# Full four-pass scores for the first batch, two weights on another queue, and a reordered norm and ranking, in a cross-attention and expert kernel

### Which function is being tuned?

```python
x = x + xattn(k=ctx, v=ctx, q=layernorm(x))      # x (4, 256, 128), ctx (4, 1601, 128)
x = x + ffn(layernorm(x))

# xattn: one head, D = 128
kp = k @ Wk.T ; vp = v @ Wv.T + bv ; qp = q @ Wq.T + bq
probs = softmax(qp @ kp.T / sqrt(128))
return (probs @ vp) @ Wo.T + bo

# ffn: 4 experts, F = 512, the 2 best of a softmax over (x @ router_w + router_b), renormalised
h = silu(x @ w1[e]) * (x @ w3[e])
return sum over e of gate[e] * (h @ w2[e])
```

### What does the change do?

The scores of batch 0 become plain fp32 products, from whole (not split) copies of q and of the transposed context, kept in buffers that are used later for other things; the low halves of batch 0 go. Wq and Wk are loaded on the sync queue behind the first rows of x, and the bias of q is a product of its own, later. Three filler products stand behind the Wq Wk product; GpSimd splits the first context only once the first rows are normalised. The third and fourth groups of context transposes stand behind the first half of the first scores. The statistics and the norm of batch 1 stand ahead in VectorE's order. In the expert stage, the norm of batch 2 stands ahead of most of the ranking, the second ranking is cut into pieces between units, other units' low halves are on VectorE, and at the end the last unit's input products stand ahead of two output products.

```diff
-    LOW_ON_DVE = (11, 12, 30, 31)
+    LOW_ON_DVE = (13, 14, 30, 31)
+    KEEP_WARM = 3
...
+        ctxT_whole = [t[:, :, :].rearrange("p n d -> p (n d)") for t in (x2, x_bias)]
+        q_whole = xn2[:, :, :].rearrange("p n d -> p (n d)")
...
-                15: [("gates", 1)], 20: [("outT", 0), ("outT", 1)], UNITS: [("outT", 2), ("outT", 3)]}
+                17: [("gates", 1)], 20: [("outT", 0), ("outT", 1)], UNITS: [("outT", 2), ("outT", 3)]}
...
             sp.dma_start(xs[:, 0], xv[:, 0]).then_inc(x0_loaded, 16)
+            sp.dma_start(wq_sb[:, :], wq).then_inc(wqk_loaded, 16)
+            sp.dma_start(wk_sb[:, :], wk).then_inc(wqk_loaded, 16)
             load_ctx(0)
...
+                pool.wait_ge(scored, 2 * NJ)
...
+            pool.wait_ge(xn1_ready, NJ)
             context_high(0)
             context_low(0)
...
-                if n == 11:
+                if n == 13:
                     gate_exp(1)
...
-            act.dma_start(bq_sb[:, :], bq.rearrange("(p o) -> p o", o=1)).then_inc(wqk_loaded, 16)
-            act.dma_start(wq_sb[:, :], wq).then_inc(wqk_loaded, 16)
-            act.dma_start(wk_sb[:, :], wk).then_inc(wqk_loaded, 16)
             nc.scalar.preload_act_table(ACT.Exp)
+            act.dma_start(bq_sb[:, :], bq.rearrange("(p o) -> p o", o=1)).then_inc(bq_loaded, 16)
...
             ln1_stats(0)
             ln1(0)
-            ctxT_low(0, 0)
-            q_low(0)
-            for g in range(1, NG):
-                ctxT_low(0, g)
-
+            ln1_stats(1)
             maxima(0)
-            ln1_stats(1)
+            ln1(1)
             ctxT_low(1, 0)
-            ln1(1)
             ctxT_low(1, 1)
             maxima(1)
...
             take_logits(1)
+            shift_logits(0)
+            ln2(B - 2)
+            compare_logits(0)
             rank_experts(0)
-            ln2(B - 2)
...
                 if n == 8:
                     take_logits(3)
+                if n == 11:
+                    shift_logits(1)
+                if n == 12:
+                    compare_logits(1)
+                if n == 13:
                     rank_experts(1)
-                if n == 13:
+                if n == 16:
                     make_gates(1)
...
+                if b == 0:
+                    if KPAD > KC:
+                        pe.wait_ge(pad_ready, 1)
+                    for c0, c1 in pieces:
+                        if j == 0:
+                            pe.wait_ge(act_took, takes(ctx_slot(b, (min(c1, KC) - 1) // BANK), "A"))
+                        ins = nc.tensor.matmul(score_columns(c0, c1), q_whole[:, q], whole_columns(c0, c1),
+                                               start=True, stop=True)
+                    ins.then_inc(scored, 1)
+                    return
...
-            pe.wait_ge(wqk_loaded, 48)
...
+            pe.wait_ge(wqk_loaded, 32)
+            nc.tensor.matmul(bank(("qk_w",))[:, 0:D], wq_sb[:, :], wk_sb[:, :], start=True, stop=True).then_inc(filled, 1)
+            for _ in range(KEEP_WARM):
+                nc.tensor.matmul(scores[:, 0:P], probs[:, 0, 0:P], probs[:, 0, 0:P], start=True, stop=True)
...
             fill_xn1T(0)
             fill_ctxT(0, 0)
+            pe.wait_ge(bq_loaded, 16)
+            open_slot(("q_bias",))
+            nc.tensor.matmul(bank(("q_bias",))[:, 0:1], wk_sb[:, :], bq_sb[:, :], start=True, stop=True).then_inc(filled, 1)
             fill_q(0)
-            for g in range(1, NG):
-                fill_ctxT(0, g)
+            fill_ctxT(0, 1)
...
             score(0, 0)
+            fill_ctxT(0, 2)
+            fill_ctxT(0, 3)
             score(0, 1)
             fill_ctxT(1, 0)
             fill_ctxT(1, 1)
             fill_woT()
+            fill_xn1T(1)
             score(1, 0)
-            fill_xn1T(1)
+            fill_q(1)
             score(1, 1)
-            fill_q(1)
...
-            for n in range(2, UNITS):
+            for n in range(2, UNITS - 1):
                 expert_a(n)
                 expert_b(n)
-                if n >= 3:
+                if n >= 3 and n < UNITS - 2:
                     (expert_out if n - 2 < UNITS - FC else last_expert_out)(n - 2)
...
+            expert_a(UNITS - 1)
+            expert_b(UNITS - 1)
+            last_expert_out(UNITS - 4)
+            last_expert_out(UNITS - 3)
             last_expert_out(UNITS - 2)
             last_expert_out(UNITS - 1)
```

More of the change, by code:

```diff
@@ L156, in xattn_moe_program, with whole_columns @@
         y_sb = x_sb
+        ctxT_whole = [t[:, :, :].rearrange("p n d -> p (n d)") for t in (x2, x_bias)]
+        q_whole = xn2[:, :, :].rearrange("p n d -> p (n d)")
+        def whole_columns(lo, hi):
+            part = lo // SPLIT_A
+            return ctxT_whole[part][:, lo - part * SPLIT_A:hi - part * SPLIT_A]
         scores = ps("scores", 2048)
@@ L166, in xattn_moe_program @@
         x0_loaded, x_loaded = sem("x0_loaded"), sem("x_loaded")
+        bq_loaded = sem("bq_loaded")
         wqk_loaded, wvo_loaded, small_loaded = sem("wqk_loaded"), sem("wvo_loaded"), sem("small_loaded")
@@ L174, in xattn_moe_program @@
         consts_ready = sem("consts_ready")
+        pad_ready = sem("pad_ready")
         pool_step = sem("pool_step")
@@ L183, in xattn_moe_program @@
         pv_done = sem("pv_done")
+        q_rounded, q_split = sem("q_rounded"), sem("q_split")
         pc_copied = sem("pc_copied")
@@ L195, in xattn_moe_program @@
         dve_step = sem("dve_step")
-        READERS = {"qk_w": "A", "woT": "A", "vo_w": "A", "out_bias": "A", "xn1T": "A", "q": "AD", "ctxT": "AD",
+        READERS = {"qk_w": "A", "q_bias": "A", "woT": "A", "vo_w": "A", "out_bias": "A", "xn1T": "A", "q": "Q", "ctxT_whole": "A", "ctxT": "AD",
                    "probsT": "A", "probsT_split": "AD", "attn": "D", "xn2T": "AD", "logits": "D", "gates": "A",
@@ L207, in score_columns, with ctx_slot @@
             return scores[:, lo + move:hi + move]
+        def ctx_slot(b, g):
+            return ("ctxT" if b else "ctxT_whole", b, g)
         def probs_slot(t, g):
             return ("probsT_split" if g < SPLIT_G else "probsT", t, g)
-        slots = [("qk_w",), ("xn1T", 0), ("ctxT", 0, 0), ("q", 0)] + [("ctxT", 0, g) for g in range(1, NG)]
+        slots = [("qk_w",), ("xn1T", 0), ctx_slot(0, 0), ("q_bias",), ("q", 0)] + [ctx_slot(0, g) for g in range(1, NG)]
         slots += [("ctxT", 1, 0), ("ctxT", 1, 1), ("woT",), ("xn1T", 1), ("q", 1), ("vo_w",), ("ctxT", 1, 2), ("ctxT", 1, 3),
@@ L461, in take_q @@
                 s = ("q", b)
+                if b == 0:
+                    act.wait_ge(act_took, takes(("q_bias",), "A"))
                 take(s)
-                nc.scalar.activation(q_hi[:, b % 2, :], bank(s)[:, 0:S], ACT.Identity,
-                                     bias=q_bias[:, 0:1]).then_inc(act_took, 1)
+                nc.scalar.activation(q_hi[:, b % 2, :] if b else q_whole, bank(s)[:, 0:S], ACT.Identity,
+                                     bias=q_bias[:, 0:1]).then_inc(q_rounded, 1)
             def take_ctxT(b, g):
-                s = ("ctxT", b, g)
+                s = ctx_slot(b, g)
                 take(s)
                 lo, hi = 4 * g * P, min(4 * (g + 1) * P, KC)
-                copy(ctxT_hi[:, b % 2, lo:hi], bank(s)[:, 0:hi - lo], s)
+                copy(ctxT_hi[:, b % 2, lo:hi] if b else whole_columns(lo, hi), bank(s)[:, 0:hi - lo], s)
             def take_probsT(t, g):
@@ L513, in weight_high @@
                 nc.scalar.activation(w_hi[:, e, which, :], w_raw[:, k % RAW, :], ACT.Copy).then_inc(wh_ready, 1)
-            act.dma_start(bq_sb[:, :], bq.rearrange("(p o) -> p o", o=1)).then_inc(wqk_loaded, 16)
-            act.dma_start(wq_sb[:, :], wq).then_inc(wqk_loaded, 16)
-            act.dma_start(wk_sb[:, :], wk).then_inc(wqk_loaded, 16)
             nc.scalar.preload_act_table(ACT.Exp)
+            act.dma_start(bq_sb[:, :], bq.rearrange("(p o) -> p o", o=1)).then_inc(bq_loaded, 16)
             take(("qk_w",))
-            qk = bank(("qk_w",))
-            nc.scalar.activation(q_bias[:, :], qk[:, D:D + 1], ACT.Copy, scale=SCALE)
-            nc.scalar.activation(qk_w[:, :], qk[:, 0:D], ACT.Copy, scale=SCALE).then_inc(act_took, 1)
+            nc.scalar.activation(qk_w[:, :], bank(("qk_w",))[:, 0:D], ACT.Copy, scale=SCALE).then_inc(act_took, 1)
             def take_weights(s, dst):
@@ L528, in _ @@
             take_ctxT(0, 0)
+            take(("q_bias",))
+            nc.scalar.activation(q_bias[:, :], bank(("q_bias",))[:, 0:1], ACT.Copy, scale=SCALE).then_inc(act_took, 1)
             take_q(0)
@@ L695, in q_low @@
             def q_low(b):
-                s = ("q", b)
-                dve.wait_ge(act_took, takes(s, "A"))
-                nc.vector.scalar_tensor_tensor(q_lo[:, b % 2, :], bank(s)[:, 0:S], q_bias[:, 0:1],
+                dve.wait_ge(q_rounded, b + 1)
+                nc.vector.scalar_tensor_tensor(q_lo[:, b % 2, :], bank(("q", b))[:, 0:S], q_bias[:, 0:1],
```

(38 more changed lines are left out.)

### What does the profiler show before the change?

One profiled execution on the slowest core, in us unless ns is written; L12 is line 12 of the kernel. 1 busy time (PEld: TensorE's weight loads), 2 busy tenths in 40 slices (PEclk: granted clock), 3 DMA queues, 4 the chain that ended last, 5 costly groups with the idle time before them and its releaser, 6 DMA issues.

```text
span 152.8 us, 2386 instructions
## 1 busy us (share of the span) xinstructions
PE 142.4 (93%) x789; PEld 120.5 (79%) x789; DVE 99.3 (65%) x225; ACT 89.7 (59%) x183; POOL 78.7 (52%) x72
## 2 busy tenths in 40 slices
PE   7897889999999999999979999989999999999981
PEld 7776768899999989998958887856868888787861
DVE  2458978767787585833968555977663946263773
ACT  3163698788578855788224777463565365665540
POOL 2830147036927580964783556339276566556700
PEclk9999999999999999999999999999999999999999
DMA  5989800003100400050000371000007002000002
GB/s 130 363 206 386 256 0 4 0 0 93 53 0 0 132 9 0 0 137 4 0 0 0 122 270 28 2 0 0 0 4 275 0 0 73 0 0 0 0 0 69
DMA packets 7509, 10.00 MB, mean 65 GB/s; under 512 B 1189, under 2 KB 5066, under 8 KB 7242
## 3 DMA queue, kind: packets, MB, share of 16 engines
q1 hardware_dynamic: 7066, 9.73, 19.2%
q10 hardware_dynamic: 432, 0.13, 0.4%
HBM read 9.31 MB, written 0.54 MB: 65 GB/s over the span
## 4 chain that ended last, share of the span: by engine, by line
PE 71%; DVE 13%; issue 7%; ACT 4%; POOL 4%; POOLq 0%; DVEq 0%; ACTq 0%
PE scores L950 8%; PE scores L952 8%; PE scores L951 8%; PE acc L950 6%; PE acc L952 6%; PE acc L951 6%; PE transit L986 5%; PE acc L1033 4%; PE scores L1006 3%; PE scores L1011 3%; PE scores L1007 3%; DVE row_max L663 2%; PE transit L977 2%; DVE xn L646 2%; POOL probsT_lo L430 2%
## 5 line engine op out<-in xcount | busy, mean ns | idle before, releaser
L430 POOL TENSOR_TENSOR probsT_lo<-probs,probsT_hi 128x512 fp32r<-128x512 f32 x19 | 24.1, 1269 | 19.8 <-ACT probsT_hi L589 19.8
L950 PE MATMUL scores<-xn2T_hi,w_hi 128*128 128x512 f32 x64 | 26.2, 410 | 0.0
L951 PE MATMUL scores<-xn2T_lo,w_hi 128*128 128x512 f32 x64 | 25.3, 395 | 0.0
L952 PE MATMUL scores<-xn2T_hi,w_lo 128*128 128x512 f32 x64 | 25.3, 395 | 0.0
L868 DVE TENSOR_TENSOR probs<-scores,probs 128x512 f32<-128x512 f32 x20 | 13.8, 689 | 16.1 <-ACT probs L583 10.3
L589 ACT ACTIVATE probsT_hi<-probs 128x512 fp32r<-128x512 f32 x20 | 12.7, 634 | 19.6 <-DVE probs L868 19.6
L583 ACT ACTIVATE probs<-scores 128x512 f32<-128x512 f32 x31 | 18.1, 587 | 1.4 <-PE scores L952 1.4
L348 POOL TENSOR_TENSOR rstd<-var_eps,neg_half 128x2 f32<-128x2 f32 x8 | 5.7, 711 | 22.7 <-DVE var_eps L641 22.6
L430 POOL TENSOR_TENSOR probsT_lo<-ctx_sb,probsT_hi 128x512 fp32r<-128x512 f32 x9 | 11.7, 1297 | 10.7 <-ACT probsT_hi L589 10.7
L663 DVE TENSOR_REDUCE row_max<-scores 128x1 f32<-128x1024 f32 (+1 forms) x16 | 15.6, 987 | 2.0 <-PE scores L1011 1.6
L487 ACT ACTIVATE probs<-scores,neg_max 128x1024 f32<-128x1024 f32 (+1 forms) x16 | 14.8, 929 | 1.8 <-DVE neg_max L667 1.8
(11 more groups left out here) (168 smaller groups left out, 345.3 us busy)
## 6 DMA issues: line engine op xcount, KB each, us to landing
w_raw<-in_L_ffn_w_dram SPq DMA_DIRECT2D x12, 256.0 KB, 3.0
ctx_sb<-gates_scratch SPq DMA_DIRECT2D x2, 1024.0 KB, 4.4
ctx_sb<-in_ctx_dram SPq DMA_DIRECT2D x6, 256.0 KB, 3.3
ctx_sb<-in_ctx_dram SPq DMA_DIRECT2D x3, 512.0 KB, 6.3
out_dram<-x_sb SPq DMA_DIRECT2D x4, 128.0 KB, 1.9
x_sb<-in_x_dram SPq DMA_DIRECT2D x1, 384.0 KB, 5.3
ctx_sb<-in_ctx_dram SPq DMA_DIRECT2D x4, 32.5 KB
x_sb<-in_x_dram SPq DMA_DIRECT2D x1, 128.0 KB, 2.5
```

The source lines that it names most:

```text
L430: nc.gpsimd.tensor_tensor(h_lo[:, n % 3, :], h_f[n % 3], h_hi[:, n % 3, :].bitcast(F32), ALU.subtract).then_inc(hl_done, 1)
L950: nc.tensor.matmul(dst, lhs_hi, rhs_hi, start=first, stop=False)
L951: nc.tensor.matmul(dst, lhs_hi, rhs_lo, start=False, stop=False)
L952: return nc.tensor.matmul(dst, lhs_lo, rhs_hi, start=False, stop=last)
```

### How fast was the old version?

| | |
|---|---|
| median of 3 runs | 154.56 us (154.27 to 155.04) |
| the profiled execution: time / span | 154.55 us / 152.8 us |
| TensorE busy (PE) | 142.4 us, 93% of the span |
| VectorE busy (DVE) | 99.3 us, 65% |
| ScalarE busy (ACT) | 89.7 us, 59% |
| GpSimd busy (POOL) | 78.7 us, 52% |
| PE busy in 0 to 32 us | 27.5 us |
| PE busy in 60 to 80 / 100 to 120 us | 18.94 / 18.97 us |

### What happened to the run time?

About level: a run takes 0.49% more time than it did.

| | before | changed |
|---|---|---|
| median of 20 runs | 154.37 us (152.66 to 155.04) | 154.80 us (154.32 to 155.54) |
| ratio, 95% interval | | 1.0049 (1.0027 to 1.0071) |
| profiled execution: time / span | 154.55 / 152.8 us | 154.79 / 153.0 us |
| PE / DVE / ACT / POOL busy | 142.4 / 99.3 / 89.7 / 78.7 us | 142.6 / 95.0 / 89.0 / 78.4 us |

The change made the kernel about half a per cent slower. The runs of both kernels fall on two levels: of these 20 runs of before 17 lie from 154.1 to 155.0 us and three from 152.7 to 153.3, of the changed kernel 12 from 154.3 to 154.9 and eight from 155.2 to 155.5.

What follows compares the result with a forecast made beforehand. TensorE, busy 93% of the span, was taken to bound nearly all of the kernel, with the chain before the first softmax. Terms 0.5 + 0.1 + 1.0 + 0.6 = 2.2 us less gave 152.4 us, range 151.0 to 153.7.

Steps and rivals of the forecast that it cites:

- 0.6 at the start: Start: 0.5 kept of 1.5 us won, after longer products and later copies, plus 0.1 for fillers speeding q's product.
- 1.0 from the norm of batch 2: Middle: starting batch 2's norm once its reciprocal root is ready removes about 1.0 of TensorE's 1.1 us wait.
- 0.6 in the expert units: Expert stage: ranking in pieces, with other units on VectorE, wins back 0.6 us.
- nothing at the end: End of the kernel: TensorE's work stays the same, so 0 was counted.
- two waits of TensorE: Expert stage: waits for GpSimd's low half, 0.7 us together, follow the one-piece second ranking; 0.6 counted back.
- TensorE, because it is busy 93% of the span, sets the end: Nearly all the kernel: TensorE's gaps, and the chain before the first softmax, set the end.
- The first norm: Start: batch 0's normalised rows took 1.45 us beside GpSimd's cast, 0.61 later; holding GpSimd back gives up to 0.8.
- the full products: Start: 512 columns take about 0.85 us against 0.69 for three passes, with 1.0 more in all.
- The low halves they avoid: Start: batch 0's scores no longer wait 0.70 us for the low half.
- The way to a slower end that the prediction named: Full products and fillers lengthen the start by 1.5 us, moved ranking only shifts waits: 155.4 us; chance of slower 0.06.

Runs made afterwards that it cites:

- the second ranking alone: Kernel before with the second ranking in pieces, its gates and exponent moved, low halves of units 13 and 14 on VectorE: 154.19 us, ratio 1.0041.

### Why was the prediction wrong?

The prediction said 152.4 us, with 2.2 us won: 0.6 at the start, 1.0 from the norm of batch 2, 0.6 in the expert units, nothing at the end. Measured was 154.80 us against 154.37, ratio 1.0049 (1.0027 to 1.0071). In the two profiled executions the account is 0.33 won at the start, nothing kept in the middle, 0.61 lost in the units: 0.28 us slower, against 0.26 read at the product of unit 30 and 0.2 in the span.

**The main cause: the units lose 0.61 us, where 0.6 of gain was counted.** The prediction took two waits of TensorE, 0.7 us together, as the price of ranking the second half in one piece, and counted most of it as won. The pieces did win: the larger wait, 0.56 us at unit 9, went (the other, 0.16 at 111.50 us, lies 12 us behind that ranking), and VectorE's product of unit 13, counted from that of unit 2, came 1.38 us earlier than before. But the low halves that VectorE makes moved from units 11 and 12 to units 13 and 14. Unit 13 then has a low half and the last ranking piece, and unit 14 a low half and the combination of an expert, all ahead of the next product in VectorE's order. From the product of unit 13 to that of unit 15 it took 6.21 us, where it had taken 3.92. TensorE then waited 1.05 us for GpSimd's low half of unit 15, ahead of which GpSimd itself had been idle 3.98 us, so the late product is the cause and not a busy GpSimd. With this part of the change alone in the kernel before, the same stretch, from the product of unit 2 to that of unit 30, lost 0.63 us. With the low halves moved to units 12 and 13 in the changed kernel, it took 63.10 us against 63.70, which is the 63.09 of before; that kernel's median of 154.65 us shows little of it, as its runs spread over a microsecond. The failed step: a wait on the busiest engine was priced without adding up, unit by unit, what VectorE has to do between two products.

**The middle: 1.0 counted, nothing kept.** Putting the norm of batch 2 ahead of the ranking did remove TensorE's wait of 1.1 us. With that part alone TensorE ran 1.26 us ahead, but VectorE's product of unit 2 started only 0.02 us earlier, and TensorE had lost its lead by the router product of batch 3, where it waited 0.6 us for a VectorE result. That kernel took 153.84 us, ratio 0.9972 (0.9921 to 1.0023). The interval is too wide to rule the gain out by itself; the start times of its units do. The step that failed is that TensorE, because it is busy 93% of the span, sets the end, so that its gaps are time: from unit 2 to about unit 8 the pace is set by the loop of ScalarE's SiLU and high half and VectorE's product, 2.4 us a unit while weights are still split, against 2.1 us of TensorE's work. Making the gates after the product of unit 2 instead of ahead of it, where VectorE waits 1.73 us for GpSimd's exponent, started that product 1.1 us earlier and gained nothing: the gates, the residual and the statistics of batch 3 then filled VectorE up to unit 3, and one addition among them took 0.87 us longer beside a GpSimd low half. Which order would turn the lead into time stays open; it was not tried.

**The start: 0.6 counted, 0.33 found in this pair of profiles, out of two large terms that were not foreseen.** The first norm did fall from 1.45 us to 0.6, as counted, but the full products cost more than counted: 1.98 us for 1024 columns instead of the 1.71 worked out from a product of 256 columns. The larger price is the order: the transposes for the second half of the scores stand behind the first half, so its copies (0.72) and products (1.21) follow in series and the second maximum starts at 12.66. With the fillers and the new queue but the old scores, the two maxima ran back to back from 10.37. That kernel reached the first transposes of batch 2 at 25.00 us against 26.76 with the full scores, and took 152.63 us. So the full scores, with the new order of transposes and norms that came with them, cost up to 1.76 us. Some 0.2 of that can be the moment at which TensorE's instructions got short, since the first context transposes started 0.23 us apart, at 5.95 and 6.18. The low halves they avoid were cheaper than they look: TensorE's waits for them came to 0.2 us before.

What pays for them is the other large term. In the profile of before TensorE's instructions had about twice their later length up to about 10 us. In another profiled run of the same start the short lengths came by 4.7 us, and its first transposes of batch 2 stood at 25.26 us instead of 27.09. The runs of before lie on two levels about 1.5 us apart, 154.4 and 152.9 us, which fits these two starts, though no execution of before itself was profiled on the faster level. In the four profiles that have the changed start the short lengths came between about 4.9 and 7.2 us, and the first transposes of batch 2 stood at 26.55, 26.76, 26.87 and 27.43. So against the slower start of before the new one gains 0.54, 0.33 and 0.22 us in three profiles and loses 0.34 in the fourth: the 0.33 is one draw of these. Against the faster start it loses 26.76 - 25.26 = 1.50, and no run of the changed kernel comes near the faster level of before: its fastest took 154.32 us. The way to a slower end that the prediction named, full products and fillers that lengthen the start by 1.5 us, is thus what is seen against the faster start, and not against the slower one. That the changed kernel's own two levels, 154.7 and 155.4 us, come from the same spread of its start is likely but not shown.

**The end: nothing counted, nothing found.** The last unit's products moved ahead, and with the rankings put back, the lead over before was 0.51 us at unit 2, 0.49 at unit 30 and 0.5 in the span.

### What carries over to other kernels?

Where one engine is busy nine tenths of the time, closing a gap on it can still be worth nothing, as here, if another engine's in-order chain sets the pace of the stage: compare the start times of that chain's own instructions, unit by unit, before counting a gap as time. Work moved out of one unit has to land in another, so add up each unit's instructions on the engine that carries them, ahead of the next product. And compare starts at the same speed of TensorE: what a change of the start costs or wins can be hidden by when its instructions get short, and the two have to be measured apart, over more than one profile.

### What did the runs show of the hardware?

TensorE's instructions were about twice as long at the start, for a time that differs between executions of the same start, while the profile's granted clock reads 1.00 in that stretch too. The chain of the kernel before has four context transposes at

```profile
7.25 0.85 PE acc L977 x4
```

or 0.21 each, and the timeline of the kernel with the second ranking alone, whose start has the same instructions, has them at 0.60 with their overlapping ends (0.11 from one to the next), its 16 warm-up instructions having taken 3.65 us instead of 3.78:

```profile
1.03 3.65 PE L1107 MATMUL acc<-probs 128*128 128x128 f32 x16 [1.03 <-DVE probs L781]
...
6.18 0.60 PE L992 MATMUL acc<-ident,ctx_sb 128*128 128x128 f32 x4
```

TensorE had been idle between the warm-up and the weights' product in both, 0.61 us in the slow one and 0.78 in the fast one, so the length of that gap does not tell them apart. The two lengths, 0.21 and 0.11 us, fit the two levels of 1.2 and 2.4 GHz. The Trainium skill's page "TensorE: Matmul & The Clock Gate" (What's actually happening) says that the array starts throttled and that activity releases it, at a point that differs between runs; the rows agree, with long instructions at first in every profile here, and the first context transposes of batch 2 at 25.26 or 27.09 us for the same start. The Trainium skill's page also warns (Seeing it yourself) that the records of the clock can be unreliable; here the granted clock of 1.00 and the lengths disagree, and the lengths decide.

A full fp32 product of 128 x 1024 columns took 1.98 us where eight instructions of 256 columns would give 1.71 by their 0.43 for two; a second half of 578 columns (577 and one of padding) took 0.99 (17.31 in the changed kernel's chain), where the same working gives 0.97. Why the 512-column pieces take some 15% more was not looked into.

GpSimd held VectorE up: with the gates behind unit 2 an addition of 128 x 2 that takes 0.16 us in the changed kernel took 1.03, from 81.00 until GpSimd's low half, begun at 80.92, had ended. The Trainium skill's page "SBUF — State Buffer" (Who interferes with whom) says that a VectorE instruction with two inputs in SBUF contends with a GpSimd instruction that reads SBUF; this row agrees.
